# Gate and up projections as seven block products for eight, with weight sums on VectorE and GpSimd

### What is the reference?

```
x = x + attn(layernorm(x))
y = layernorm(x)                          # [tokens, 2048]
up_gate = einsum('bsd,hd->bsh', y, W1)    # h = 8192
up_lin  = einsum('bsd,hd->bsh', y, W3)
hidden  = fwht(silu(up_gate) * up_lin)    # Walsh-Hadamard over the 8192
x = x + einsum('bsh,dh->bsd', hidden, W2)
```

### What does the change do?

The weights of a pair (two row blocks) form a 2 by 2 matrix of blocks: two row blocks by two halves of the 2048 inputs. The tokens form another: two input halves by two token halves. For 30 of the 32 pairs the four results (rc 11, 12, 21, 22) are now made from seven block products of eight matmuls each, in place of eight; the products use sums of blocks. The sums of the tokens (`y2_sums`) are made once, by VectorE, those of the weights anew for each pair: VectorE's for the gate (`g_sums`), GpSimd's for the up projection (`w3_sums`). Some products are added up in PSUM, with a copy of the bank taken by ScalarE on the way; others are added by VectorE. The last four row blocks keep the old form. Weights now come a pair at a time into two buffers. Half of the scatter, that of the second token half, goes to a DRAM scratch and is read back later in four parts. The diff, cut to its core, shows the parts of GpSimd, SyncE's queue, ScalarE, VectorE and TensorE in this order; `load_w3(m + 1)` waits for `lin(m - 1, 4)`, `load_w1(m + 2)` for `gate(m, 4)`, and `gate(m, k)` is built like `lin(m, k)`.

```
+PRODUCTS = (1, 2, 5, 6, 3, 7, 4)
...
+            def w3_sums(m):
+                w = w3_sb[m % 2]
+                a11, a12 = w[:, 0, 0:8, :], w[:, 0, 8:16, :]
+                a21, a22 = w[:, 1, 0:8, :], w[:, 1, 8:16, :]
+                e.wait_ge(s_w3[m % 2], 16 * (m // 2 + 1))
...
+                    e.wait_ge(s_lp, p_count(m - 1, 7))
+                e.tensor_tensor(w3_sum[3], a11, a21, ALU.subtract).then_inc(s_lsum, 1)
+                e.wait_ge(s_lsum, 4 * m + 1)
+                e.tensor_tensor(a21, a21, a22, ALU.add).then_inc(s_lsum, 1)
+                e.wait_ge(s_lsum, 4 * m + 2)
+                e.tensor_tensor(w3_sum[2], a21, a11, ALU.subtract).then_inc(s_lsum, 1)
+                e.wait_ge(s_lsum, 4 * m + 3)
+                e.tensor_tensor(w3_sum[4], a12, w3_sum[2], ALU.subtract).then_inc(s_lsum, 1)
+
+            load_w1(0)
+            load_w3(0)
+            load_w1(1)
+            for m in range(NM):
+                load_w3(m + 1)
+                w3_sums(m)
+                load_w1(m + 2)
+            load_w3(NM + 1)
...
             for m in range(NM):
+                e.wait_ge(s_h1e, 4 * m + 2)
+                for s in range(2):
+                    row = s * 64 + 2 * m
+                    e.dma_start(out=h1_dram[row:row + 2, :, :].rearrange("r p t -> (r p) t"),
+                                in_=h1s[s][:, 512:1024]).then_inc(s_scr, 16)
                 e.wait_ge(s_h1e, 4 * m + 4)
                 for da in range(2):
                     for s in range(2):
                         row = s * 64 + 2 * m + da
-                        e.dma_start(out=hp[row:row + 1, :, :],
-                                    in_=h1s[s][da * 64:(da + 1) * 64, :]).then_inc(s_sc, 16)
+                        e.dma_start(out=hp[0][row:row + 1, :, :],
+                                    in_=h1s[s][da * 64:(da + 1) * 64, 0:512]).then_inc(s_sc, 16)
...
+            for k in range(4):
+                e.dma_start(out=hp[1][:, 16 * k:16 * (k + 1), :],
+                            in_=h1_dram[:, 16 * k:16 * (k + 1), :]).then_inc(s_hp1[k], 16)
...
+            for m in range(NM):
+                g_copy(m, 1, 11)
+                if m == 0:
+                    l_copy(m, 1, 11)
+                silu(m, 11)
+                g_copy(m, 5, 22)
+                g_copy(m, 6, 12)
                 if m >= 1:
+                    lo_copy(m - 1, 1)
+                silu(m, 12)
+                silu(m, 22)
+                if m >= 1:
+                    l_copy(m, 1, 11)
+                    lo_copy(m - 1, 0)
+                    silu(m, 21)
+                    l_copy(m, 5, 22)
+                else:
+                    l_copy(m, 5, 22)
+                    silu(m, 21)
+                l_copy(m, 6, 12)
...
+            def y2_sums(t):
+                cols = slice(t * 128, (t + 1) * 128)
+                b11, b21 = y2[0][:, 0:8, cols], y2[0][:, 8:16, cols]
+                b12, b22 = y2[1][:, 0:8, cols], y2[1][:, 8:16, cols]
+                t1, t2, t3, t4 = [y2s[k][:, :, cols] for k in (1, 2, 3, 4)]
+                e.wait_ge(s_y2t, 16 * (5 + t))
+                e.tensor_tensor(t1, b12, b11, ALU.subtract).then_inc(s_y2s, 1)
...
+            def w_sums(w, sums, s_sum, m):
+                a11, a12 = w[:, 0, 0:8, :], w[:, 0, 8:16, :]
+                a21, a22 = w[:, 1, 0:8, :], w[:, 1, 8:16, :]
+                e.tensor_tensor(sums[3], a11, a21, ALU.subtract).then_inc(s_sum, 1)
+                e.tensor_tensor(a21, a21, a22, ALU.add).then_inc(s_sum, 1)
...
+            def g_out(m, k, rc, copy, b):
+                e.wait_ge(s_gp, p_count(m, k))
+                e.wait_ge(s_gcp, 3 * m + copy)
+                e.tensor_tensor(gf[rc], gf[rc], bank[b], ALU.add).then_inc(s_gf, 1)
...
+            for m in range(NM):
+                if m >= 1:
+                    l_out(m - 1, 7, 22, 2, 3)
+                    gated(m - 1, 22)
+                g_out(m, 2, 11, 1, 1)
+                if m >= 1:
+                    gated(m - 1, 21)
...
+                if m >= 1:
+                    combine(m - 1, 1)
+                g_out(m, 3, 12, 3, 2)
+                g_out(m, 7, 22, 2, 0)
+                if m + 1 < NM:
+                    g_sums(m + 1)
+                if m >= 1:
+                    combine(m - 1, 0)
+                    l_out(m, 2, 11, 1, 4)
+                    gated(m, 11)
+                l_out(m, 3, 12, 3, 5)
+                gated(m, 12)
...
+            def product(w, sums, k, dst, m):
+                wts, mov = operands(w, sums, k)
...
+                for c in range(8):
+                    mm = e.matmul(dst, wts[:, c, :], mov[:, c, :],
+                                  start=(k in (1, 2, 5) and c == 0), stop=(c == 7),
+                                  skip_group_check=True)
+                return mm
...
+            def lin(m, k):
+                if k == 1:
+                    e.wait_ge(s_w3[m % 2], 16 * (m // 2 + 1))
+                    if m >= 1:
+                        e.wait_ge(s_hid, 4 * m)
+                if k == 2 and m >= 1:
+                    e.wait_ge(s_lf, 3 * m - 2)
+                if k == 5:
+                    e.wait_ge(s_lsum, 4 * m + 2)
+                    if m >= 1:
+                        e.wait_ge(s_lf, 3 * m - 1)
+                if k == 6:
+                    e.wait_ge(s_lcp, 3 * m + 1)
+                    e.wait_ge(s_lsum, 4 * m + 3)
+                if k == 3:
+                    e.wait_ge(s_lcp, 3 * m + 2)
+                    e.wait_ge(s_lsum, 4 * m + 4)
+                if k == 7:
+                    e.wait_ge(s_lcp, 3 * m + 3)
+                if k == 4:
+                    e.wait_ge(s_lf, 3 * m + 3)
+                dst = bank[{1: 3, 6: 3, 7: 3, 4: 3, 2: 4, 5: 5, 3: 5}[k]]
+                product(w3_sb[m % 2], w3_sum, k, dst, m).then_inc(s_lp, 1)
...
-            for u in range(128):
-                a, tt = UNITS[u]
...
+            for m in range(NM):
+                gate(m, 1)
+                gate(m, 2)
+                if m == 0:
+                    lin(m, 1)
+                    lin(m, 2)
+                else:
+                    lin(m - 1, 4)
+                gate(m, 5)
+                gate(m, 6)
+                if m >= 1:
+                    had(m - 1, 1)
+                gate(m, 3)
+                gate(m, 7)
+                if m >= 1:
+                    lin(m, 1)
+                    had(m - 1, 0)
+                    lin(m, 2)
+                    gate(m, 4)
+                    lin(m, 5)
+                else:
+                    lin(m, 5)
+                    gate(m, 4)
+                lin(m, 6)
+                lin(m, 3)
+                lin(m, 7)
```

More of the change, by code:

```diff
@@ L27 @@
 TAIL = NA - 4
-UNITS = ([(a + da, tt) for a in range(0, TAIL, 2) for tt in range(2) for da in range(2)]
-         + [(a, tt) for tt in range(2) for a in range(TAIL, NA)])
-UNIT_OF = {at: u for u, at in enumerate(UNITS)}
+NM = TAIL // 2
+TAIL_UNITS = [(a, tt) for tt in range(2) for a in range(TAIL, NA)]
+PRODUCTS = (1, 2, 5, 6, 3, 7, 4)
 def build_program():
@@ L46, in build_program @@
     x2_dram = nc.dram_tensor("x2_scratch", [OWN, D], F32, kind="Internal").ap()
+    h1_dram = nc.dram_tensor("h1_scratch", [128, 64, 512], BF16, kind="Internal").ap()
     es = ExitStack()
@@ L89, in build_program @@
         xb = [carve(R0 + (104 + 8 * i) * KB, F32, 4, 512) for i in range(3)]
-        hp = carve(R0, BF16, 64, OWN)
+        hp = [carve(R0 + 64 * KB * i, BF16, 64, 512) for i in range(2)]
         pt = carve(R1, BF16, NJ, 512)
@@ L107, in build_program @@
         wv_early = [carve(R0 + 88 * KB, BF16, 16, 128), carve(R0 + 92 * KB, BF16, 16, 128)]
-        sg = [carve(R3 + KB * i, BF16, 512) for i in range(6)]
-        h1s = [carve(R3 + 6 * KB + 2 * KB * i, BF16, OWN) for i in range(2)]
+        sg = [carve(R0 + (86 + i) * KB, BF16, 512) for i in range(8)]
+        gf = {k: carve(R0 + (94 + 2 * i) * KB, F32, 512) for i, k in enumerate((11, 12, 22))}
+        lf = {k: carve(R0 + (80 + 2 * i) * KB, F32, 512) for i, k in enumerate((11, 12, 22))}
+        h1s = [carve(R0 + (100 + 2 * i) * KB, BF16, OWN) for i in range(2)]
         x3 = [carve(R3 + 2 * KB * i, F32, 512) for i in range(4)]
@@ L157, in build_program @@
         s_y2t = sem("s_y2t")
[L158 to L161, removed]
+        s_y2s = sem("s_y2s")
+        s_w1 = sems("s_w1_", 2)
+        s_w3 = sems("s_w3_", 2)
+        s_gsum = sem("s_gsum")
+        s_lsum = sem("s_lsum")
+        s_gp = sem("s_gp")
+        s_lp = sem("s_lp")
+        s_gcp = sem("s_gcp")
+        s_lcp = sem("s_lcp")
+        s_gf = sem("s_gf")
+        s_lf = sem("s_lf")
+        s_tg = sem("s_tg")
+        s_tl = sem("s_tl")
         s_silu = sem("s_silu")
@@ L224, in pool_program, with load_w1 @@
                 load_wv(i)
-            for a in range(NA):
-                if a == 0:
+            def load_w1(m):
+                if m == 0:
                     e.wait_ge(s_v, 16)
[L228 to L235, removed]
+                elif m == 1:
```

(270 more changed lines are left out.)

112 lines of the change are left out of this document (75 added, 37 removed).

### What does the profiler show before the change?

How to read it: one execution, slowest core, us unless ns; L and a number is a source line. 1 busy time by engine, 2 the same in 40 slices (tenths; PEclk the granted TensorE clock), 3 DMA queues, 4 the chain that set the end, 5 groups by cost and what they waited for, 6 DMA issues and landing times.

```text
span 1973.2 us, 24996 instructions; the slowest of 8 cores (1970.7 to 1973.2 us)
## 1 busy us (share of the span) xinstructions
PE 1916.3 (97%) x10012; PEld 886.0 (45%) x10012; DVE 497.6 (25%) x716; ACT 299.5 (15%) x493; POOL 135.9 (7%) x248
## 2 busy tenths in 40 slices
PE   5679999999999999999999999999999999999999
PEld 5534444444444444444444444444444334444445
DVE  7994605000552111111111111111113330000000
ACT  5752031011001111111111111111112220000000
POOL 4000000000000000000000000000001010010100
PEclk9989999999999999999999999999999999999999
DMA  9930009542965999999999999999989566491940
GB/s 156 158 53 1 1 1 168 118 77 43 218 187 91 96 79 98 102 94 79 100 102 94 76 102 102 91 79 103 102 61 139 76 117 140 95 161 43 152 97 30
DMA packets 87152, 191.49 MB, mean 97 GB/s; under 512 B 24320, under 2 KB 41984, under 8 KB 84352
## 3 DMA queue, kind: packets, MB, share of 16 engines
q0 software_dynamic: 47424, 134.23, 46.7%
q1 hardware_dynamic: 34368, 46.87, 27.9%
q10 hardware_dynamic: 5248, 8.78, 1.7%
HBM read 286.33 MB, written 16.78 MB: 154 GB/s over the span
## 4 chain that ended last, share of the span: by engine, by line
PE 93%; DVE 4%; DMA 2%; issue 1%; POOL 0%; ACT 0%; DVEq 0%; another core or an unknown queue 0%; ACTq 0%; POOLq 0%
PE pp L871 23%; PE pp L857 22%; PE pp L882 20%; PE pp L769 8%; PE pp L798 6%; PE pp L813 6%; PE pp L759 3%; DVE bn L468 3%; PE pp L931 3%; DMA arena<-xT 2%; PE pp L839 1%; PE pp L826 1%; PE pp L690 1%; DVE mx L481 1%; PE pp L667 0%
## 5 line engine op out<-in xcount | busy, mean ns | idle before, releaser
L871 PE MATMUL pp<-arena 128*128 128x512 bf16 x2048 | 463.4, 379 | 0.0
L857 PE MATMUL pp<-arena 128*128 128x512 bf16 x2048 | 462.9, 379 | 0.0
L882 PE MATMUL pp<-arena 128*128 128x512 bf16 x1792 | 392.3, 379 | 0.2 <-DVE arena L595 0.2
L857 PEld LDWEIGHTS pp<-arena 128*128 128x128 bf16 x2048 | 200.3, 98 | 241.7
L871 PEld LDWEIGHTS pp<-arena 128*128 128x128 bf16 x2048 | 197.7, 98 | 247.3 <-issue 13.2
L882 PEld LDWEIGHTS pp<-arena 128*128 128x128 bf16 x1792 | 172.7, 98 | 217.3 <-issue 13.6
L595 DVE TENSOR_TENSOR arena<-arena,pp 128x512 bf16<-128x512 bf16 x128 | 88.1, 688 | 601.3 <-PE pp L871 601.3
L401 ACT ACTIVATE arena<-pp 128x512 bf16<-128x512 f32 x128 | 76.4, 597 | 785.9 <-PE pp L857 785.9
L769 PE MATMUL pp<-arena 128*128 128x512 bf16 x768 | 167.8, 379 | 0.0
L769 PEld LDWEIGHTS pp<-arena 128*128 128x128 bf16 x768 | 74.5, 98 | 91.7 <-issue 3.4
L798 PE MATMUL pp<-arena 128*128 128x512 bf16 x512 | 110.7, 379 | 0.0
(11 more groups left out here) (85 smaller groups left out, 974.5 us busy)
## 6 DMA issues: line engine op xcount, KB each, us to landing
arena<-w1H POOLq DMA_DIRECT2D x64, 512.0 KB, 9.3
arena<-w3H POOLq DMA_DIRECT2D x64, 512.0 KB, 8.4
arena<-w2H POOLq DMA_DIRECT2D x64, 512.0 KB, 7.0
arena<-xT POOLq DMA_DIRECT2D x32, 512.0 KB, 51.6
arena<-arena SPq DMA_DIRECT2D x120, 128.0 KB, 13.1
arena<-wvH POOLq DMA_DIRECT2D x16, 512.0 KB, 5.5
arena<-woH POOLq DMA_DIRECT2D x4, 2048.0 KB, 24.9
arena<-xT SPq DMA_DIRECT2D x8, 1024.0 KB, 6.6
```

Of the source, the lines that this page charges most:

```text
L857: mm = e.matmul(bank[u % 2], w1_sb[a % 4][:, c, :], y2[:, c, tt * 512:(tt + 1) * 512], start=(c == 0), stop=(c == 15))
L871: mm = e.matmul(bank[2 + u % 2], w3_sb[a % 4][:, c, :], y2[:, c, tt * 512:(tt + 1) * 512], start=(c == 0), stop=(c == 15))
L882: mm = e.matmul(bank[4 * (p % 2) + tc], hp[:, b, (4 * tg + tc) * 128:(4 * tg + tc + 1) * 128], w2_sb[q % 16][:, b % 4, :], start=(b == 0), ...
```

### How fast was the old version?

| what | before |
|---|---|
| time, median of 3 runs | 1973.71 us (1973.68 to 1973.91) |
| the profiled execution, slowest core | 1973.2 us |
| busy: TensorE, VectorE, ScalarE, GpSimd | 1916.3, 497.6, 299.5, 135.9 us |
| matmuls of gate (L857) and up (L871) | 2048 and 2048 |
| their share of the chain that ended last | 22% and 23% |
| granted TensorE clock in the gate and up stage | full (1.00) |

### What was expected?

TensorE was taken to bound the gate and up stage, with the added work running beside it. 1973.7 us less 103.5 saved over 30 pairs plus 6 charged for head and tail gave 1876 us, range 1867 to 1896.

### Faster or slower?

The edit saved 2.5% of the run time.

| what | before | after |
|---|---|---|
| time, median | 1973.81 us (1973.68 to 1974.11) | 1923.48 us (1923.0 to 1923.85) |
| ratio, 95% interval | | 0.9745 (0.9731 to 0.9759) |
| the profiled execution, slowest core | 1973.2 us | 1922.3 us (other cores from 1908.4) |
| busy: TensorE, VectorE | 1916.3, 497.6 us | 1823.6, 759.8 us |
| busy: ScalarE, GpSimd | 299.5, 135.9 us | 405.1, 360.1 us |

The kernel is 50.3 us faster. The forecast was 1876 us with a range up to 1896: the direction was right, about half of the gain did not come.

What follows compares the result with a forecast made beforehand.

Steps and rivals of the forecast that it cites:

- 103.5 us saved: Gate and up stage: two products, 3.45 us, leave TensorE's path in each of 30 pairs.
- 6 us charged: Added cost: TensorE waiting about 4 us at the head of gate and up, and 2 us for the tail.
- Two of sixteen products leave the path of every pair: Gate and up: a pair becomes 14 products of eight matmuls instead of 16, saving 3.45 us.
- VectorE, ScalarE and DMA do not bound the steady stage: Gate and up: added work runs beside TensorE, about 10 us more per pair on VectorE; the scatter into single partitions is halved.
- the 5.5 allowed: VectorE, per pair: four weight sums of 1,024 elements, each at most twice 0.69 us.
- GpSimd's sums fit: Each pair: four sums between its third and thirteenth product, about 16 us, so 4 us each; estimate 2.3 us.
- the way to slower: GpSimd, partly blocked by VectorE, needs 5.5 us per sum; pairs wait 6 us, gain 3.45; about 2050 us; slower 0.04.
- The head of the stage costs about 4 us: First pair needs all normalized tokens and sums after four products, 6.9 us, not eight, 13.8; TensorE waits about 4 us.
- The tail costs 2 us: End of the stage: a charge of 2 us added to the forecast time.

### Why was the forecast right in direction and wrong in size?

The forecast summed 103.5 us saved (30 pairs at 3.45 us) and 6 us charged. Point by point:

- **Two of sixteen products leave the path of every pair: right, slightly too large.** A pair went from 28.29 to 25.07 us with TensorE busy throughout. That is 3.22 us, or 97 us over 30 pairs. The missing 0.23 us per pair, 7 us in all, went to the Hadamard step made in two halves, 0.89 us where it was 0.65; the forecast had no term for it.
- **VectorE, ScalarE and DMA do not bound the steady stage: right.** The chain there is TensorE alone. The scatter queue's share fell from 50.9% to 11.8%, and TensorE never waited for the part that is read back from DRAM. One bound was too tight: a weight sum on VectorE was to take at most twice 0.69 us, and the first of a pair took 2.24; the four together, 4.4 us, are still below the 5.5 allowed.
- **GpSimd's sums fit: right.** One takes 2.14 us on average against 4 us allowed, and the 5.5 us of the way to slower did not come. The Trainium skill's page GPSIMD Engine Reference (3.1) has 4.5 us for 2,048 fp32 elements, which led to an estimate of 2.3 us for 1,024. The trace is near it, with 2.14 us for 1,024 bf16 elements.
- **The head of the stage costs about 4 us: wrong, it cost 47 us.** This is the step that failed. I had counted which tokens the first pair needs, and then priced the last normalization, transpose and sums as if the transpose took its usual time. It does not, since the change also moves weight loads: the new buffers lie where the attention's data still is, so 3 MB of loads that had landed long before now start within 10 us of the transpose of the seventh of eight token tiles. The kernel before already showed it: its first transpose ran beside the first weight loads and took 17.6 us, with TensorE busy elsewhere. Nor did the long wait come after four products, for tokens, as the forecast had it: it came after one, for the PSUM bank of VectorE's last eviction, as VectorE was waiting for that transpose.
- **The tail costs 2 us: it cost nothing.** The part from the second Hadamard pass on takes 468.4 us, 468.9 before.

So 97 us gained less 47 us lost is 50, and 50.3 was measured. **The main cause of the missing gain is that collision: weight loads running beside a transpose that the stage waits for.** The transpose that takes 4.3 us alone took 25.7 to 39.7 us on the eight cores. VectorE waited for it with the last eviction behind it, and TensorE for VectorE, 33.4 us on the slowest core. Of the rest of the 47 us, 6.4 is a wait behind VectorE's last token sums, three of which took 2.4 to 2.6 us in place of 0.69 beside GpSimd's sums, 1.6 are short waits for token sums, and 5.8 are matmuls at a lower clock; these were not taken away one by one. With the three loads held until the transposes had landed, the transposes took 4.3 us again and the kernel 1898.94 us, though TensorE then waits 16.6 us for the first up weights. With the token sums moved behind the last normalization and the loads left alone, nothing was gained (1924.58 us): the order in VectorE's program is not the cause. With two row blocks' loads held back in the kernel before, its transpose took 20.4 us and its time 1984.47 us.

The Trainium skill's page DMA: Bandwidth & Descriptors (Queues, rings and completion order) says that each DMA engine takes turns between the queues it has work for, a packet at a time. The runs agree in kind: the transpose's queue moves small packets (2,096 of them with 0.52 MB between 591 and 632 us), the load's moves large ones (399 with 2.92 MB), and both get slower side by side. Taking turns alone does not give the length: with only the 1 MB load of the first up weights beside it, the transpose took 23.5 to 28.2 us on seven cores, and 8.5 us on the eighth, where that load was issued 0.36 us later. How long a turn is, and what else the two share, no run here shows.

What remains between 1898.94 us and the forecast is named by the traces: a head that still loses 20 us where 4 were charged (16.6 of them the wait for the held load, some 3 a lower clock behind it), and the 7 us of the Hadamard halves. A plan of the buffers that loads the first up weights earlier was not tried.

### What carries over to other kernels?

When a change moves buffers, list which loads become free to start later than before, and what else is in flight then: a transfer on the critical path may not be priced by its duration in a quieter place. A steady stage that behaves nearly as forecast can still lose half of a gain in its first microseconds, so add up the head, the steady part and the tail separately, by the same landmarks in both traces. And hold the suspected transfers back before reordering the engine that is seen to wait; here the engine named by the wait, VectorE, was only passing it on.

### What did the runs show of the hardware?

- A transpose by DMA of one 128-token tile (0.52 MB) took 4.3 us alone, 23.5 to 28.2 us on seven cores beside a single 1 MB load, and 25.7 to 39.7 us beside three. The length does not follow the bytes of the loads. The load suffers as well: 27.4 us to landing, against 10.15 us with the transposes out of the way. On the eighth core the single load was issued 0.76 us behind the transpose, not 0.40, and the two took 9.6 and 8.5 us; that was seen once.
- Beside three loads the odd cores lost more than the even ones: transposes of 38.7 to 39.7 us and 25.7 to 27.4 us, and spans of 1918.8 to 1922.3 us and 1908.4 to 1911.0 us. Why they differ was not tried.
- VectorE's weight sums, two inputs in SBUF, took 0.69 us by themselves, and 2.24 us on average for the first of a pair, which meets GpSimd's last sum (at 1008.67 us it started 0.1 us behind it and took 2.56). At the head of the stage three of the last four token sums took 2.4 to 2.6 us while GpSimd summed. The Trainium skill's page SBUF — State Buffer (Who interferes with whom) says that such an operation contends with a GpSimd one that reads SBUF, and that the second to start is blocked; the trace agrees. In the steady stage it cost no time, since TensorE waited for neither; at the head it stands in the chain before the wait of 6.4 us.
